# A rounding pass of the last feed-forward, moved from VectorE to ScalarE

## The edit

The scaling of the tile by `r2` with `RND` added is issued by ScalarE, in place, just ahead of its quantizing pass. A new semaphore `ratio` tells ScalarE that `r2` is there; ScalarE now raises `rounded` itself and waits for it. VectorE no longer makes that pass; its other work and its order stay.

```diff
@@ scalar @@
                         fin.root(0)
                     if i >= 1:
                         t = i - 1
+                        act.wait_ge(ratio, t + 1)
+                        nc.scalar.activation(h[t % 2][:, :], h[t % 2][:, :], ACT.Identity, scale=r2[:, t:t + 1],
+                                             bias=RND).then_inc(rounded, 1)
                         act.wait_ge(rounded, t + 1)
                         if t >= 2:
                             act.wait_ge(turned, t - 1)
@@ vector @@
                     link(nc.vector.reciprocal(r2[:, tc], m2[:, tc]))
-                    link(nc.vector.tensor_scalar(r2[:, tc], r2[:, tc], cin[:, tc], 127.0, ALU.mult, ALU.mult))
-                    nc.vector.tensor_scalar(h[t % 2][:, :], h[t % 2][:, :], r2[:, tc], RND, ALU.mult,
-                                            ALU.add).then_inc(rounded, 1)
+                    nc.vector.tensor_scalar(r2[:, tc], r2[:, tc], cin[:, tc], 127.0, ALU.mult, ALU.mult).then_inc(ratio, 1)
                     link(nc.vector.tensor_tensor(out[:, tc], m2[:, tc], down_scale[:, :], ALU.mult))
```

More of the change, by code:

```diff
@@ L3276, in L3_ffn @@
         py = [pb(f"f3_y{i}", [P, 256]) for i in range(2)]
-        with stage(g, "f3_cin f3_x_scaled f3_x_made f3_x_turned f3_x_stored f3_product f3_silu f3_h f3_chain f3_rounded f3_q "
+        with stage(g, "f3_cin f3_x_scaled f3_x_made f3_x_turned f3_x_stored f3_product f3_silu f3_h f3_chain f3_ratio f3_rounded f3_q "
                       "f3_turned f3_hT f3_y " + Carry.NAMES + " " + Finish.NAMES) as (
-                block, cin_ready, x_scaled, x_made, x_turned, x_stored, product, silud, h_ready, chain, rounded, quantized,
+                block, cin_ready, x_scaled, x_made, x_turned, x_stored, product, silud, h_ready, chain, ratio, rounded, quantized,
                 turned, hT_ready, y_ready, *sems):
```

## What the kernel has to compute

```python
def _quant_act(x):
    scale = 127.0 / jnp.clip(jnp.max(jnp.abs(x), axis=-1, keepdims=True), EPS, None)
    xq = jnp.clip(jnp.round(x * scale), -128.0, 127.0) / scale
    return x + jax.lax.stop_gradient(xq - x)

def bitlinear(x, w):
    return jnp.einsum('btc,oc->bto', _quant_act(x), _quant_weight(w))
h = bitlinear(x, w_gate_up)
a, b = jnp.split(h, 2, axis=-1)
h = jax.nn.silu(a) * b
return bitlinear(h, w_down)
...
x = _layernorm(x + _L3_ffn_ref(x, L3_ffn_w_gate_up, L3_ffn_w_down), axis=-1)
```

## The kernel as it stood

| What | Value |
|---|---|
| median of 3 runs (lowest to highest) | 1778.69 us (1774.87 to 1780.73) |
| profiled execution, its time | 1779.11 us |
| profiled execution, its span | 1777.2 us |
| busy over the span: TensorE / VectorE / ScalarE | 1500.0 / 1291.2 / 1076.7 us |
| 1744 to 1749 us, one tile's turn: TensorE / VectorE / ScalarE busy | 3.28 / 4.78 / 3.33 us |
| granted TensorE clock there, as a share of full speed | 1.00 |
| VectorE's rounding pass (L3417), 128x1024 | 754 ns |
| ScalarE's quantizing pass (L3363), 128x1024 | 1046 ns |

### One profiled run, no edit

How to read it: one execution, slowest core, us unless ns; L and a number is a source line. 1 busy time by engine, 2 the same in 40 slices (tenths; PEclk the granted TensorE clock), 3 DMA queues, 4 the chain that set the end, 5 groups by cost and what they waited for, 6 DMA issues and landing times. The chain is left out here.

```text
span 1777.2 us, 26832 instructions
## 1 busy us (share of the span) xinstructions
PE 1500.0 (84%) x9125; PEld 917.6 (52%) x9125; DVE 1291.2 (73%) x2627; ACT 1076.7 (61%) x2417; POOL 567.0 (32%) x512
## 2 busy tenths in 40 slices
PE   6957999999999989889889879885999979647935
PEld 3643566666667763566763346663222235335623
DVE  3776766767566545799968559656999967785788
ACT  2125756666565425799947748534998843616835
POOL 0205423123130000699925130022992000234540
PEclk9989999999999999999999979998555579867969
DMA  5000000000000011011126340324999930010000
GB/s 233 27 5 30 1 1 1 1 1 1 1 1 1 1 50 42 25 60 48 37 49 111 78 90 6 140 42 95 173 178 182 181 72 1 7 62 33 2 1 24
DMA packets 213831, 93.07 MB, mean 52 GB/s; under 512 B 205984, under 2 KB 207008, under 8 KB 211904
## 3 DMA queue, kind: packets, MB, share of 16 engines
q1 hardware_dynamic: 213552, 90.97, 22.9%
q10 hardware_dynamic: 144, 0.40, 0.1%
HBM read 39.36 MB, written 1.11 MB: 23 GB/s over the span
## 5 line engine op out<-in xcount | busy, mean ns | idle before, releaser
L1104 POOL TENSOR_TENSOR ss_u<-dx,b_rows 128x512 f32<-128x512 f32 x128 | 158.0, 1327 | 195.8 <-POOLq L198 193.9
L2312 ACT ACTIVATE qc_p<-qc_s,qc_bias,sq 128x1024 int16<-128x1024 f32 x128 | 154.1, 1204 | 20.5 <-DVE qc_bias L2278 8.1
L802 ACT ACTIVATE gq_p<-gq_s,gq_bias,gq_rq 128x512 f32<-128x512 f32 x128 | 98.5, 773 | 110.7 <-DVE gq_bias L869 110.6
L2276 DVE TENSOR_REDUCE qc_mx<-qc_s 128x1 f32<-128x1024 f32 x128 | 155.5, 1215 | 4.8 <-PE qc_s L2211 4.6
L1201 DVE TENSOR_TENSOR_SCAN ss_h<-ss_decay,ss_u 128x512 f32<-128x512 f32 x128 | 154.4, 1220 | 4.3 <-ACT ss_decay L1114 1.9
L723 POOL TENSOR_TENSOR gq_xw<-gq_x,weights 128x512 f32<-128x512 f32 x48 | 54.9, 1145 | 319.4 <-ACT gq_x L750 318.1
L2211 PE MATMUL qc_s<-kT,qT 64*128 64x512 bf16 x256 | 130.8, 618 | 10.2 <-ACT qc_p L2312 6.0
L658 PE MATMUL gq_s<-gq_KT,gq_QT 128*128 128x512 f32 x256 | 122.2, 600 | 2.5 <-ACT gq_p L802 2.5
L680 PE MATMUL gq_o<-gq_pT,gq_V 128*128 128x256 f32 x512 | 121.2, 379 | 1.4 <-DVE gq_pT L905 1.4
L866 DVE TENSOR_REDUCE gq_mx<-gq_s 128x1 f32<-128x512 f32 x128 | 88.1, 691 | 43.6 <-PE gq_s L658 42.8
L905 DVE COPY gq_pT<-gq_t 128x512 f32<-128x512 f32 x64 | 44.3, 692 | 95.9 <-PE gq_t L668 95.7
(11 more groups left out here) (641 smaller groups left out, 3713.7 us busy)
## 6 DMA issues: line engine op xcount, KB each, us to landing
b_rows<-b_rows SPq DMA_DIRECT2D x16, 512.0 KB, 3.7
weights<-in_weights SPq DMA_DIRECT2D x1, 5248.0 KB, 17.1
weights<-in_weights SPq DMA_DIRECT2D x1, 4864.0 KB, 17.8
weights<-in_weights SPq DMA_DIRECT2D x1, 3072.0 KB, 10.1
weights<-in_weights SPq DMA_DIRECT2D x2, 1155.0 KB, 6.4
weights<-in_weights SPq DMA_DIRECT2D x1, 2156.0 KB, 8.1
qc_pT<-qc_p SPq DMA_TRANSPOSE x128, 3.3
weights<-in_weights SPq DMA_DIRECT2D x1, 1410.0 KB, 9.2
```

What stands on the lines that cost most here:

```text
L802: nc.scalar.activation(pr[c % 2][:, t, :], sc[t][:, :], ACT.Exp, bias=bias[:, c, t:t + 1], scale=rq[b % 2][:, t, u:u + 1], accum_out=sm[:, ...
L1104: nc.gpsimd.tensor_tensor(u_in[i % 3][:, :], dx[:, m, hf * HT:hf * HT + HT], rows.rows[c % 2][:, n % rows.NEACH, :], ALU.mult).then_inc(in ...
L2276: nc.vector.tensor_reduce(mx[:, i:i + 1], sc[i % 3][:, :], AX.X, ALU.max, negate=True).then_inc(maxed, 1)
L2312: nc.scalar.activation(pi[i % R][:, :], sc[i % 3][:, :], ACT.Exp, bias=bias[:, i:i + 1], scale=sq[:, t, h:h + 1], accum_out=sm[:, i:i + 1] ...
```

## Forecast, written ahead of the run

The prediction took the end stage as bound by a ScalarE-TensorE loop of 4.94 us a tile; 8 x 1.10 = 8.8 us added to 1778.7 us gave 1787.5 us, between 1784.6 and 1790.8 us.

## On the chip

Slower: a run takes 0.91% more time than it did.

The changed kernel takes 1796.15 us as the median of 4 runs (1792.39 to 1800.52), the kernel before 1778.88 us (1774.87 to 1780.73, 4 runs). The ratio is 1.0091, with a 95% interval from 1.0073 to 1.0109: 0.91% of 1778.9 us is 16.2 us, with 13 to 19 us inside the interval. This ratio is estimated from the runs of both kernels and is not the quotient of the two medians, which lie 17.3 us apart; where this text gives a loss in us for a ratio, it is the ratio that counts. The kernel became slower, as forecast, but by about twice the 8.8 us of the forecast.

The account below looks back on a forecast made before the run.

Parts of the forecast that it names:

- What bounds the stage: Final stage: a loop through ScalarE and TensorE, one turn per tile, 4.94 us; VectorE's 0.75 us lie beside it.
- Where the new pass lies: On the loop, between the second Silu and the quantizing pass on ScalarE, not hidden by idle time, paid for all 8 tiles.
- Its price: New ScalarE pass on the 128x1024 tile: 1.05 us plus 0.05 us wait, 1.10 us a tile, 8.8 us in sum.
- The clock: Slower side: a TensorE that idles more could be granted a lower clock, with some us more; no number given.
- The strongest way to the other side: VectorE itself set the 4.94 us, ScalarE's loop had slack; kernel ends near 1778 us; within 0.3% given 6%, faster 2%.

## Afterwards

### Why the prediction was right in its direction and wrong in its size

**The main cause.** The change put 1.17 to 1.19 us a tile on the loop that sets the pace, about 9.3 us for eight tiles. By making TensorE wait longer in each turn it also lost part of TensorE's clock, which cost 6 us or somewhat more. This is shown by a run that filled TensorE's wait in the changed kernel with ten matmuls a turn whose products nobody reads: the loss fell from 16.2 us (0.91%, interval 0.73 to 1.09%) to 10.1 us (0.57%, interval 0.42 to 0.71%), and where turns had taken up to 7.7 us, they all took 6.1 us or less. The same filling in the kernel before gave a ratio of 0.9991 (0.9978 to 1.0004). With the filling the last tile was still at half clock, which cost about 1.2 us of the 10.1 us.

**What bounds the stage: right.** The prediction took one loop as the limit, at 4.94 us a turn: ScalarE's quantizing pass, then TensorE's transposes, down product and next products, then ScalarE's two Silus. With VectorE's rounding pass left out and nothing in its place, the turn stayed at 4.94 us and the kernel at a ratio of 0.9995 (0.9983 to 1.0007). So the 0.75 us taken from VectorE were worth nothing; it waited 0.70 us for the Silu instead.

**Where the new pass lies: right.** The prediction put the new pass on this loop. It comes behind the second Silu and ahead of the quantizing pass, with its ratio there 3.4 us before (ready at 1747.35 us, the pass at 1750.71 us). Adding such a pass to the kernel before, with VectorE's kept and the output unread, cost 0.91% (0.70 to 1.13%), as much as the change.

**Its price: a little low.** The prediction took 1.05 us for the pass, as for the quantizing pass, and 0.05 us for the wait behind it, 1.10 us a tile. The new pass takes 1.14 us and the wait 0.03 us, 1.17 us together. A turn at full clock grew from 4.94 to 6.13 us, by 1.19 us, in which the last 0.02 us are about what two digits can tell. This raises the sum from 8.8 to about 9.3 us: with the ten unread matmuls in both kernels, they differed by that much between the first Silu and the last quantizing pass. The prediction was right to count the pass in full: the quantizing pass needs its result. In the run with a pass that nobody reads, the two overlapped by 0.10 us and a turn at full clock grew by 1.04 us only. The new pass differs from the quantizing one in that it reads its scale from memory, one value a row. The Trainium skill, page "ScalarE: Activation LUTs", section "What ACT_TABLE_LOAD costs", gives about 93 ns for each such operand and about 93 ns for the overlap of passes that follow one another; the traces agree, with 1.14 - 1.05 = 0.09 us and 0.10 us.

**The clock: the step that failed.** The prediction said that a TensorE that idles more could be granted a lower clock, "with some us more", but it put no number on this term, left it out of the time and ended the range at 1790.8 us. With the pass at 9.3 us in place of 8.8 us the time would have been 1788.0 us, inside the range; the clock is what carries it out. Before, TensorE waited 1.7 us in each turn but the last, where it waited 2.69 us, and its clock stood at 1.00 from 1733 to 1770 us. After, it waited 2.90 us, and the clock was 0.50 from 1753 to 1756 us, 0.56 from 1766 to 1769 us, 0.68 from 1732 to 1742 us and 0.66 from 1779 to 1784 us.

A turn with a fallen clock takes 7.62 us in place of 6.13, since the transposes, the down product and the next products all lie on the loop: transposes and down product together took 1.2 us more, the first pair of products 0.3 us more, and behind it the clock was up again. Against eight turns at full clock, the profiled execution lost 1.7, 1.6, 1.5 and 1.5 us in four turns and 1.2 us in the last tile, and won 1.3 us in the first, where the clock rose earlier than before: 6.2 us. The 9.3 us of the pass and these 6.2 us are the 15.5 us by which the stage grew. No run shows what brought the early rise in the first tile. The execution taken apart here was the quickest of four. In all four the time went with the mean granted clock of the whole kernel: 1792.39 us at 0.886, 1794.79 at 0.884, 1797.51 at 0.879 and 1800.52 at 0.878. So the median of 1796.15 us probably holds more of this loss, but only one of the four has a trace. The Trainium skill, page "TensorE: Matmul & The Clock Gate", section "HAM oscillation — how this bites in real kernels", tells of a loop in which TensorE waits in each turn and every turn then starts at the low clock. The trace agrees that waits in the loop bring the low clock, but here three turns behind the same wait of 2.90 us kept the full one.

**It could have been priced.** The trace of the kernel before has products at either clock. Each line of its timeline for TensorE is a pair of matmuls of 512 columns (start and duration in us first):

```profile
1730.46 1.06 PE L3303 MATMUL f_b<-wgu,f_xq 128*128 128x512 bf16 x2
1731.32 1.06 PE L3303 MATMUL f_a<-wgu,f_xq 128*128 128x512 bf16 x2
...
1740.00 0.59 PE L3303 MATMUL f_a<-wgu,f_xq 128*128 128x512 bf16 x2
1740.43 0.59 PE L3303 MATMUL f_b<-wgu,f_xq 128*128 128x512 bf16 x2
```

From one pair to the next it is 0.86 us early in the stage, at a clock of 0.50, and 0.43 us later, at 1.00. The transposes, the down product and the four pairs of products in a turn have as many columns as seven such pairs, so an estimate for a turn wholly at half clock is up to 7 x 0.43 = 3.0 us more. Four such turns of eight would have put the upper end of the range near 1800 us. How many turns would lose the clock, these rows don't tell; measured were 1.5 to 1.7 us in four turns, since the clock rose again within each.

**The strongest way to the other side** that the prediction named was VectorE as the true limit, with slack for ScalarE. The run without VectorE's pass excludes it: the turn stayed at 4.94 us.

### What to carry to other kernels

Find the loop that sets the pace before you move work between engines. An engine without a gap can still lie beside it, and here 0.75 us a tile taken from VectorE, busy 4.78 of 5 us, were worth nothing, while a pass of 1.14 us given to ScalarE, busy 3.33 of 5 us, was paid in full. When a change makes each turn of such a loop longer, TensorE waits longer in each turn too: price the turn also at half clock and put it in the range. Unread matmuls in TensorE's wait are a cheap test of whether a loss comes from the clock.

### What the runs showed of the hardware that was not expected

The clock didn't fall in every turn: behind nearly equal waits of 2.90 us, the transposes ran at half clock in four turns and at full clock in three. Single waits of about this length went both ways too. In the kernel before, the last tile's transposes and down product ran at full clock behind a wait of 2.69 us, with waits of 1.7 us ahead of it (start and duration, and in brackets the wait, in us):

```profile
1767.58 0.62 PE L3314 MATMUL f_t<-ident_b,f_hq 128*128 128x128 bf16 x8 [2.69 <-ACT f_hq L3363]
1768.04 1.04 PE L3322 MATMUL f_y<-wdn,f_hT 128*128 128x256 bf16 x8
```

In the changed kernel with ten unread matmuls a turn, the last tile's ran at half clock behind a wait of 2.79 us, with waits of 1.81 us ahead of it. The filling shortens the wait and adds work at once, so no run separates which of the two kept the clock up. In the changed kernel with the filling, behind waits of 1.81 us, with 1.25 us of unread matmuls ahead of them, no turn between 1738 and 1779 us lost it. A kernel can be made faster by work that nobody uses: ten matmuls a turn took the changed kernel from 0.91% over the kernel before to 0.57%.
